# Transposes of a head pair in the bank of its own mix, mixes at steps 6, 7, 9, 10, logits three steps later

## The edit

The transposes of a pair leave the score ring and go into bank 7, the bank of the pair's own mix. The next pair's first mix waits until ScalarE has copied them out. The mixes of a pair come at its steps 6, 7, 9 and 10, the transposes at step 11; before, the mixes came at 4, 6, 8 and 10 and the transposes at 14. Logits, and all that follows them, lag the scores by 26 steps instead of 23. `ao` has two buffers instead of four.

```diff
--- before.py
+++ after.py
@@ -884,9 +884,9 @@
 NG = HEADS // GH
 UNITS = HEADS * Q
 GSTEPS = GH * Q
-LAG = GSTEPS + 7
+LAG = GSTEPS + 10
 RING = 16
-PAIR_AT, SQUARES, OT_AT, PROJ_AT = 14, 12, 19, 22
+MIX_AT, PAIR_AT, SQUARES, OT_AT, PROJ_AT = (6, 7, 9, 10), 11, 12, 19, 22
 SLOTS_C1, LAG_C1 = 4, 3
 
 
@@ -1077,7 +1077,7 @@
         mparts = ph.sb("mparts", [P, 2, Q, 2, SPLIT, GH], BF16)
         mT = ph.sb("mT", [2 * SPLIT * GH, 2, S], BF16)
         pT = ph.sb("pT", [P, RING, S])
-        ao = ph.sb("ao", [P, 4, S])
+        ao = ph.sb("ao", [P, 2, S])
         ot = ph.sb("ot", [P, Q, HEADS, 2, 32])
         rr = ph.sb("rr", [P, Q * HEADS, 2])
         oh = ph.sb("oh", [P, Q * HEADS, HV])
@@ -1089,10 +1089,10 @@
         qk_in = [ph.counter("qk_in0"), ph.counter("qk_in1")]
         max_in = [ph.counter("max_in0"), ph.counter("max_in1")]
         (consts_in, ones_set, values_set, ident_set, lam_step, lam_exp, v_in, v_ready, stored, max_split, max_remainder, tile_made,
-         tile_done, pair_done, logit_made, prob_made, mixed, mixed_read, rates_made, sums_read, squares_made,
+         tile_done, pair_done, turned, logit_made, prob_made, mixed, mixed_read, rates_made, sums_read, squares_made,
          mean_made, root_made, scale_made, scaled) = (ph.counter(n) for n in (
              "consts_in", "ones_set", "values_set", "ident_set", "lam_step", "lam_exp", "v_in", "v_ready", "stored", "max_split",
-             "max_remainder", "tile_made", "tile_done", "pair_done", "logit_made", "prob_made", "mixed",
+             "max_remainder", "tile_made", "tile_done", "pair_done", "turned", "logit_made", "prob_made", "mixed",
              "mixed_read", "rates_made", "sums_read", "squares_made", "mean_made", "root_made", "scale_made", "scaled"))
 
         run = count
@@ -1115,9 +1115,6 @@
             out = [("score", s // UNITS, 2 * (s % UNITS) + half) for half in range(2) if s < units]
             if group_at(s) is not None:
                 out += [("maxima", group_at(s), 0)]
-            p = (s - LAG - PAIR_AT) // (2 * Q)
-            if 0 <= p < pairs and s == pair_tile_step(p):
-                out += [("pair", p, 0)]
             for n in range(run):
                 if s == last_pair[n] + OT_AT:
                     out += [("oT", n, 0), ("oT", n, 1)]
@@ -1125,14 +1122,16 @@
                     out += [("proj", n, 0), ("proj", n, 1)]
             return out
 
-        order = [t[0] for s in range(steps) for t in tiles(s)]
-        pair_counts = [sum(k == "pair" for k in order[:i + 1]) for i in range(len(order))]
-
-        def tiles_until(step):
+        def done_until(step):
             return sum(len(tiles(s)) for s in range(step + 1))
 
-        def done_until(step):
-            return sum(t[0] != "pair" for s in range(step + 1) for t in tiles(s))
+        def pair_at(s):
+            p = (s - LAG - PAIR_AT) // (2 * Q)
+            return p if 0 <= p < pairs and s == pair_tile_step(p) else None
+
+        def mix_at(s):
+            p, r = divmod(s - LAG - MIX_AT[0], 2 * Q)
+            return Q * p + MIX_AT.index(r + MIX_AT[0]) if 0 <= p < pairs and r + MIX_AT[0] in MIX_AT else None
 
         def unit(u):
 
@@ -1192,10 +1191,7 @@
                     nonlocal made
                     bank, slot = made % 3, n % 2
                     if made >= 3:
-                        if order[made - 3] == "pair":
-                            pe.wait_ge(pair_done.sem, pair_counts[made - 3])
-                        else:
-                            pe.wait_ge(tile_done.sem, made - 2 - pair_counts[made - 3])
+                        pe.wait_ge(tile_done.sem, made - 2)
                     if kind == "score":
                         k, half = k // 2, k % 2
                         head, m = k // Q, k % Q
@@ -1216,10 +1212,6 @@
                             last = nc.tensor.transpose(psb[0:2 * SPLIT * GH, m * P:(m + 1) * P],
                                                        mparts[:, n % 2, m, :, :, :].rearrange("p a b c -> p (a b c)"),
                                                        identb[:, :])
-                    elif kind == "pair":
-                        pe.wait_ge(mixed_read.sem, n + 1)
-                        for q in range(Q):
-                            last = nc.tensor.transpose(ps[:, bank, q * P:(q + 1) * P], ao[:, n % 4, q * P:(q + 1) * P], ident[:, :])
                     elif kind == "oT":
                         pe.wait_ge(scaled.sem, 2 * (n + 1))
                         oq = oh[:, :, :].rearrange("p (q h) e -> p q (h e)", q=Q)
@@ -1254,7 +1246,7 @@
                     m = w % Q
                     pe.wait_ge(prob_made.sem, 2 * w + 2)
                     if m == 0 and w >= Q:
-                        pe.wait_ge(mixed_read.sem, w // Q)
+                        pe.wait_ge(pair_done.sem, w // Q)
                     if 2 * w % UNITS == 0:
                         pe.wait_ge(v_ready.sem, 2 * w // UNITS + 1)
                     for i in range(4):
@@ -1264,6 +1256,12 @@
                                                 skip_group_check=True)
                     mixed(last)
 
+                def pair(p):
+                    pe.wait_ge(mixed_read.sem, p + 1)
+                    for q in range(Q):
+                        last = nc.tensor.transpose(ps[:, 7, q * P:(q + 1) * P], ao[:, p % 2, q * P:(q + 1) * P], ident[:, :])
+                    turned(last)
+
                 for s in range(steps):
 
                     for t in tiles(s)[:2]:
@@ -1273,8 +1271,10 @@
                         logits(u)
                     for t in tiles(s)[2:]:
                         tile(*t)
-                    if u >= 4 and (u - 4) % 2 == 0 and (u - 4) // 2 < units // 2:
-                        mix((u - 4) // 2)
+                    if mix_at(s) is not None:
+                        mix(mix_at(s))
+                    if pair_at(s) is not None:
+                        pair(pair_at(s))
 
             @block.scalar
             def _(act):
@@ -1295,21 +1295,18 @@
                         if t >= RING:
                             act.wait_ge(mixed.sem, (t - RING) // 4 + 1)
                         prob_made(nc.scalar.activation(pT[:, t % RING:t % RING + 2, :], ps[:, bank:bank + 2, :], ACT.Exp, scale=HD ** -0.5))
-                    for t in tiles(s - 1) if s else []:
-                        if t[0] == "pair":
-                            p = t[1]
-                            at = tiles_until(s - 2) + [k[0] for k in tiles(s - 1)].index("pair")
-                            act.wait_ge(tile_made.sem, at + 1)
-                            n, h = p // (HEADS // 2), 2 * (p % (HEADS // 2))
-                            if n and h == 0:
-                                act.wait_ge(sums_read.sem, 2 * n)
-                            pair_done(nc.scalar.copy(
-                                ot[:, :, h:h + 2, :, :].rearrange("p q h c e -> p q (h c e)"),
-                                ps[:, at % 3, :].rearrange("p (q r) -> p q r", q=Q)))
-                    if u >= 10 and (u - 10) % 8 == 0 and (u - 10) // 8 < pairs:
-                        p = (u - 10) // 8
-                        act.wait_ge(mixed.sem, Q * (p + 1))
-                        mixed_read(nc.scalar.copy(ao[:, p % 4, :], ps[:, 7, :]))
+                    w, p = mix_at(s), pair_at(s)
+                    if w is not None and w % Q == Q - 1:
+                        act.wait_ge(mixed.sem, w + 1)
+                        mixed_read(nc.scalar.copy(ao[:, w // Q % 2, :], ps[:, 7, :]))
+                    if p is not None:
+                        act.wait_ge(turned.sem, p + 1)
+                        n, h = p // (HEADS // 2), 2 * (p % (HEADS // 2))
+                        if n and h == 0:
+                            act.wait_ge(sums_read.sem, 2 * n)
+                        pair_done(nc.scalar.copy(
+                            ot[:, :, h:h + 2, :, :].rearrange("p q h c e -> p q (h c e)"),
+                            ps[:, 7, :].rearrange("p (q r) -> p q r", q=Q)))
                     if s == LAG + 1:
                         act.wait_ge(lam_step.sem, 2)
                         lam_exp(nc.scalar.activation(le[:, :], le[:, :], ACT.Exp))
@@ -1326,8 +1323,6 @@
                     nonlocal made
                     bank = made % 3
                     made += 1
-                    if kind == "pair":
-                        return
                     dve.wait_ge(tile_made.sem, made)
                     if kind == "score":
                         k, half = k // 2, k % 2
```

## The computation

```python
q = q.reshape(B, N, H, 2, HD)          # B=16, N=512, H=16, HD=8
k = k.reshape(B, N, H, 2, HD)
v = v.reshape(B, N, H, 2 * HD)
lam = jnp.exp(jnp.sum(lambda_q1 * lambda_k1)) - jnp.exp(jnp.sum(lambda_q2 * lambda_k2)) + LAMBDA_INIT

def sdpa(qi, ki):
    s = jnp.einsum('bnhd,bmhd->bhnm', qi, ki) * scale
    p = jax.nn.softmax(s, axis=-1)
    return jnp.einsum('bhnm,bmhe->bhne', p, v)
a1 = sdpa(q[:, :, :, 0], k[:, :, :, 0])
a2 = sdpa(q[:, :, :, 1], k[:, :, :, 1])
o = a1 - lam * a2
o = _rms_norm(o, sub_norm_w, EPS) * (1.0 - LAMBDA_INIT)
```

## Where the time went without the edit

| | before |
|---|---|
| time, median of three runs | 7250.43 us |
| the profiled execution, its own time | 7258.62 us |
| span of the profile | 7257.0 us |
| TensorE busy over the span | 5812.1 us (80%) |
| VectorE busy over the span | 3813.1 us (53%) |
| ScalarE busy over the span | 2709.7 us (37%) |
| score reductions (L1336), busy, and idle just before them | 1282.8 us, 480.2 us |
| exponentials (L1297), busy, and idle just before them | 1029.1 us, 729.1 us |

### Its profile

One profiled execution on the slowest core, in us unless ns is written; L12 is line 12 of the kernel. 1 busy time (PEld: TensorE's weight loads), 2 busy tenths in 40 slices (PEclk: granted clock), 3 DMA queues, 4 the chain that ended last, 5 costly groups with the idle time before them and its releaser, 6 DMA issues. The chain is left out here.

```text
span 7257.0 us, 71631 instructions
## 1 busy us (share of the span) xinstructions
PE 5812.1 (80%) x24900; PEld 2952.0 (41%) x24900; DVE 3813.1 (53%) x8244; ACT 2709.7 (37%) x3560; POOL 1033.8 (14%) x720
## 2 busy tenths in 40 slices
PE   5876887777677777777876989599979968698998
PEld 3544453234112111121213444356645644355567
DVE  5776774124677767676773323255445547422221
ACT  3443443125365656565663323132223314111100
POOL 2232322024011010101010111000000000211112
PEclk8888888989788888898898999799989989899999
DMA  0000003666332232323211111000000003222245
GB/s 22 19 13 13 19 19 103 194 196 207 75 35 37 31 41 26 44 28 42 30 25 54 66 54 64 34 12 18 9 15 12 12 24 121 81 85 69 81 118 139
DMA packets 369001, 415.12 MB, mean 57 GB/s; under 512 B 25696, under 2 KB 342880, under 8 KB 368480
## 3 DMA queue, kind: packets, MB, share of 16 engines
q1 hardware_dynamic: 360608, 392.58, 22.0%
q0 software_dynamic: 6144, 16.79, 0.8%
q10 hardware_dynamic: 1920, 1.57, 0.1%
HBM read 289.75 MB, written 119.54 MB: 56 GB/s over the span
## 5 line engine op out<-in xcount | busy, mean ns | idle before, releaser
L1336 DVE TENSOR_REDUCE c1b_mx<-c1b_psum 128x1 f32<-128x512 f32 x2048 | 1282.8, 684 | 480.2 <-PE c1b_psum L1208 479.5
L1297 ACT ACTIVATE c1b_pT<-c1b_psum 128x1024 f32<-128x1024 f32 x1024 | 1029.1, 1025 | 729.1 <-PE c1b_psum L1248 693.0
L1208 PE MATMUL c1b_psum<-c1b_ks,c1b_qs 48*128 48x512 bf16 x2048 | 613.3, 426 | 366.8 <-ACT c1b_ot L1306 198.1
L1208 PEld LDWEIGHTS c1b_psum<-c1b_ks,c1b_qs 48*128 48x128 bf16 x2048 | 140.8, 96 | 1209.8 <-DVE c1b_mx L1336 738.7
L1262 PE MATMUL c1b_psum<-c1b_pT,c1b_v 128*32 128x512 f32 x4096 | 627.9, 683 | 0.7 <-ACT c1b_ao L1312 0.6
L1248 PE MATMUL c1b_psum<-c1b_qs,c1b_ks 51*128 51x512 bf16 x2048 | 527.4, 419 | 104.0 <-DMA c1b_qs<-c1b_mT 101.0
L2491 PE MATMUL d_psum<-d_xT,d_w 128*128 128x512 f32 x1024 | 446.2, 596 | 1.8 <-DVE d_xT L2510 1.8
L622 POOL TENSOR_TENSOR a_gm<-a_gm,a_t 128x512 f32<-128x512 f32 x240 | 323.6, 1348 | 156.9 <-DVE a_t L610 130.2
L610 DVE SCALAR_TENSOR_TENSOR a_t<-a_ex,a_bdt,a_psum 128x128 f32<-128x128 f32 x1024 | 278.7, 343 | 91.0 <-PE a_psum L588 41.8
L2518 ACT ACTIVATE d_gate<-d_psum 128x512 f32<-128x512 f32 x128 | 76.4, 597 | 628.6 <-PE d_psum L2491 628.6
L2491 PEld LDWEIGHTS d_psum<-d_xT,d_w 128*128 128x128 f32 x1024 | 196.0, 192 | 242.9 <-issue 242.2
(11 more groups left out here) (396 smaller groups left out, 9689.0 us busy)
## 6 DMA issues: line engine op xcount, KB each, us to landing
b_w<-in_w SPq DMA_DIRECT2D x64, 1024.0 KB, 10.3
scratch_qk_parts<-c1a_parts SPq DMA_DIRECT2D x64, 384.0 KB, 2.6
c_x<-scratch_x SPq DMA_DIRECT2D x48, 512.0 KB, 4.0
d_w<-in_w SPq DMA_DIRECT2D x48, 512.0 KB, 6.2
c1b_qs<-scratch_qk_parts SPq DMA_DIRECT2D x180, 128.0 KB
c1b_ks<-scratch_qk_parts SPq DMA_DIRECT2D x180, 128.0 KB
c_w<-in_w SPq DMA_DIRECT2D x16, 1024.0 KB, 8.0
scratch_x<-c_x SPq DMA_DIRECT2D x32, 512.0 KB, 2.9
```

The lines of the kernel that those rows point to most:

```text
L1208: last = nc.tensor.matmul(ps[:, bank, :], qs[rows, slot, head, m * P:(m + 1) * P], ks[rows, slot, head, :], start=True, stop=True)
L1297: prob_made(nc.scalar.activation(pT[:, t % RING:t % RING + 2, :], ps[:, bank:bank + 2, :], ACT.Exp, scale=HD ** -0.5))
L1336: tile_done(nc.vector.tensor_reduce(mx[:, g % 2, m, head % GH, half:half + 1], ps[:, bank, :], AX.X, ALU.max, negate=True))
```

## Expected

In undisturbed stretches of phase c1b, VectorE's 16 score reductions a pair were taken to set the pace. Terms of 80 + 60 + 45 = 185 us off 7250 gave 7065 us, range 6950 to 7180.

## On the chip

Change in run time: -3.6%.

| kernel | median | runs | ratio to the kernel before, 95% interval |
|---|---|---|---|
| before | 7249.27 us (7244.36 to 7258.05) | 4 | |
| after | 6991.35 us (6981.87 to 6997.35) | 4 | 0.9642 [0.9625, 0.9658] |

The kernel is 258 us faster (3.6%), inside the forecast range. All of it, to within about 1 us, comes from phase c1b: the last work of the phase (the bias addition into `c1b_so`) starts at 3895.8 us before and 3635.3 us after, and what follows takes the same time.

What follows compares the result with a forecast made beforehand.

Steps and rivals of the forecast that it cites:

- the pair's steps: Phase c1b, 128 pairs: 115 to 190 us gained at VectorE, less 65 us for neighbouring mixes; taken as about 80 us.
- shorter waits for the maxima: TensorE in c1b: 15 waits, 96.3 us; three more steps of lead, 4 to 6 us each, save 60 us.
- the clock: After waits for the maxima in c1b the clock was 0.50; each shortened wait gives back some more, 45 us.
- The stall behind the held bank: Score ring: transposes hold a bank until ScalarE's copy; VectorE loses 0.9 to 1.5 us a pair, 115 to 190 us.
- give-back: Two mixes in neighbouring steps, twice a pair, ask more of TensorE than reductions hide: 0.5 us a pair, 65 us lost.
- Both ScalarE copies in neighbouring steps: ScalarE in a pair's steps: moving both copies into neighbouring steps should fit; no size given.
- whether the transfer lands at a fixed time after the gather's start: Condition on the 60 us for the maxima: it holds if the transfer's delay doesn't follow the gather itself.
- The way to a slower kernel: Mixes in a burst starve reductions over 1.5 us a pair, lull lowers clock, maxima keep gather's pace: 7290 us; slower 0.05.

## Review

### Why the prediction was right, and where it missed

The kernel went from 7249.27 to 6991.35 us, 258 us less; forecast were 185 us less, 7065 us, with a range of 6950 to 7180. Direction and range held. The sum of the forecast was 80 us for the pair's steps, 60 us for shorter waits for the maxima and 45 us for the clock. The first term was too small, and adding the terms as if they were separate was wrong.

**Main cause.** The transposes of a pair no longer hold one of the three banks from which VectorE takes its score maxima. With the transposes put back into that ring, and all else of the change kept, the kernel took 7276.31 us, 1.0025 [1.0014, 1.0036] of the kernel before: the whole gain gone, with 197.4 us of waits of the score matmuls for ScalarE's copy, 124 times. In the kernel after there is no such wait. The bank alone does not bring the whole gain either: with the bank moved, the mixes in their new places and the old lag of 23 steps the kernel took 7162.23 us, 1.4% less than before.

**The stall behind the held bank: right in mechanism, too small in size.** The forecast said 0.9 to 1.5 us a pair at VectorE, 115 to 190 us, and then gave back 0.5 us a pair (65 us) for two mixes in neighbouring steps, which left 80 us. This give-back is the step that failed. A pair at full clock went from 12.50 to 11.11 us, 178 us if all 128 pairs had run so. In the steps with a mix VectorE waited 0.22 to 0.31 us, no more in a burst than outside it: with the ring free, TensorE issues the next scores before the mix, and VectorE has work while a 1.06 us mix runs. With the mixes at 4, 6, 8 and 10 again, and the rest of the change kept, the kernel took 7026.98 us, so the burst brings 0.4% instead of costing. What the forecast feared is seen only at half clock: there a mix took 1.93 us, and VectorE waited 1.95 and 1.54 us behind two neighbouring ones.

How much the quicker pairs brought can be estimated from VectorE's share at full clock. In windows of 4 us from 1908 us to the end of the phase, the kernel before had 1344 of 1988 us at full clock with VectorE busy 0.778 of it, the kernel after 1412 of 1728 us with 0.864. VectorE's work is the same (1440 and 1443 us), so work over share gives the time. Depending on which part is changed first, the quicker pace is worth 135 to 165 us and the waits with the clock 95 to 125 us. Against the forecast's 80 and 105 us, the miss lies in the pair's term.

**Both ScalarE copies in neighbouring steps: right.** The transposes wait 30.9 us in all for the first copy, 0.7 us at most.

**The waits for the maxima: right in size.** Forecast 60 us, measured 101.0 to 54.0 us, 47 us. The time from the transfer's issue to the point of its use grew by less than the 4 to 6 us forecast, from 8.5 to 11.4 us in the waits shown here (15.72 less 7.23, and 14.46 less 3.06), since the steps had become quicker. The forecast left open whether the transfer lands at a fixed time after the gather's start, in which case a longer lead would gain nothing. It does not: in the kernel before it was issued 22 us after the gather's first, in the kernel after 13 us, and it took as long in both. From the issue on ScalarE's queue to TensorE's start it took 15.7 us in one batch before, 14.5 us in one after and 14.7 us in one with the lag put back to 23; over all the waits of these three kernels it was 13.2 to 16.0 us. The kernel before:

```profile
2666.23 1.50 ACTq L1289 DMA_DIRECT2D c1b_qs<-c1b_mT  x2
...
2681.95 0.61 PE L1248 MATMUL c1b_psum<-c1b_qs,c1b_ks 51*128 51x512 bf16 x2 [7.23 <-DMA c1b_qs<-c1b_mT]
```

With the lag put back to 23, issue and start in the timeline:

```profile
2495.49 1.50 ACTq L1289 DMA_DIRECT2D c1b_qs<-c1b_mT  x2
...
2510.15 0.61 PE L1240 MATMUL c1b_psum<-c1b_qs,c1b_ks 51*128 51x512 bf16 x2 [7.33 <-DMA c1b_qs<-c1b_mT]
```

and of the kernel after:

```profile
2442.20 1.50 ACTq L1289 DMA_DIRECT2D c1b_qs<-c1b_mT  x2
...
2456.66 0.60 PE L1240 MATMUL c1b_psum<-c1b_qs,c1b_ks 51*128 51x512 bf16 x2 [3.06 <-DMA c1b_qs<-c1b_mT]
```

With the lag at 23 and the gathers left out from the third batch on, no batch without a gather waited, though the maxima were used as little as 7.2 us after the issue.

**The clock: right in sign; the sum of separate terms was the second miss.** Forecast 45 us. The 95 to 125 us estimated above, less 47 us of waits, leave 50 to 80 us for it. But the parts depend on each other. The longer lag alone, on the kernel before, brought 0.5% (7212.99 us), where the forecast counted 105 us for it; on top of the freed bank the same three steps brought 2.2% (7162.23 us without them). The traces show two differences that bear on it; how much of the 1.7% each accounts for was not measured.

- In the ring, the three steps move every second pair's transposes right ahead of the tile of the maxima. VectorE then waited 96.4 us for that tile, before 0.6 us, and in 44 of 47 stretches of 16 steps without a wait for the maxima the clock fell. With the transposes in bank 7 this collision cannot arise.
- With the bank free, a lag of 23 steps has 109.4 us of waits, and the clock falls in 41 of 47 stretches without a wait, where the steps without a mix lie just behind the tile of the maxima. At 26 steps these are 54.0 us and 11 of 47. The mean clock of the phase is 0.86 and 0.92.

Faster steps also make a lead counted in steps shorter in time, from 8.5 to 7.3 us at a lag of 23, but that added only 8 us of waits (101.0 to 109.4 us).

**The way to a slower kernel.** The forecast's strongest way to the other side, 7290 us, needed reductions starved by over 1.5 us a pair and a lull that lowers the clock. At full clock the first did not happen. A time near it, 7276.31 us, was measured only with the transposes back in the ring.

Open is what exactly lowers the clock in stretches without any wait for the maxima, as at 0.79 with a lag of 31 steps, 2490 to 2500 us, TensorE busy 8.99 of 10 us. The traces show where these spells fall, not why one stretch has one and the next has none.

### What to carry to other kernels

In a ring that feeds the pacing engine, a tile that another engine must drain stalls the feeder for as long as that engine is busy with something else; give such a tile a bank that is idle just then, here the one whose contents it was made from. A prefetch distance counted in steps shrinks in microseconds when the steps get faster, here from 8.5 to 7.3 us, so look at it again in the same change. A change of that distance also moves the tiles of the later stage against those of the earlier one: list what comes to stand beside what. The same three steps were worth 0.5% where they put two tiles of the ring together, and 2.2% where they did not. Price coupled parts of a change together.

### What the hardware showed

- A transfer of the maxima, 12 KB a piece, took 13.2 to 16.0 us from issue to use while the gather moved some 60 GB/s in packets of about 1 KB, with the DMA engines busy only 0.57 of the time. Without the gather it took at most about 7.2 us. By the Trainium skill, page "DMA: Bandwidth & Descriptors", section "Queues, rings and completion order", a DMA engine alternates between its queues packet by packet, and the write that signals completion lands only after all earlier writes of that engine, across its queues. The long time beside a gather on another engine's queue agrees with that; the runs don't tell the two effects apart.
- Waits cost more than their length. With the bank moved and the gathers kept, a lag of 31 steps instead of 23 took away all 109.4 us of waits and gave 205 us (7162.23 to 6957.09 us). With the gathers left out at a lag of 23, 95 us of waits less gave 159 us (7162.23 to 7003.02 us), and in the windows of 4 us the time below full clock fell from 708 to 396 us. By the Trainium skill, page "TensorE: Matmul & The Clock Gate", section "What's actually happening", the clock is set by how busy TensorE has lately been. The 0.54 after a wait of 7.33 us agrees.
- The clock also fell without a wait. At the lag of 23 with the bank moved it was 0.50 from just after 2444 us until just after 2450 us; TensorE had been busy 0.65 and 0.80 us in the 2 us before 2444 us, and 0.84 to 1.00 us in each of the five before those. What sets this spell apart from like stretches that stayed at 1.00 is open.
